# A graph attention layer: capping the first rows on another engine, and two chunks of x on another DMA queue

### Which function is being tuned?

```python
h = x @ W
s1 = h @ a[:128, 0]
s2 = h @ a[128:, 0]
e = leaky_relu(s1[:, None] + s2[None, :], 0.2)
att = softmax(where(adj > 0, e, -1e12), axis=1)
z = x + elu(att @ h)
out = (z - mean(z)) / sqrt(var(z) + 1e-5)     # per row
```

### Which lines change?

ScalarE's queue takes the second and the fourth chunk of x (`x_c1` ahead of the identity matrix, `x_c3` behind it); SyncE's queue keeps `x_next` and `x_c2`. The second unit of `adj` is loaded in two halves with a semaphore each, as the first unit was. GpSimd writes `early_r` limited to `CUT` into a new tile, `early_cut`; VectorE no longer limits `early_r` in place, and reads `early_cut` from the third step on. ScalarE scales `y` of steps 2 and 3 behind the mask of each, not ahead of both.

```diff
--- before.py
+++ after.py
@@ -126,6 +126,7 @@
         early_f_bias = sb("early_f_bias", [P, 1])
         early_q = sb("early_q", [P, EARLY])
         early_r = sb("early_r", [P, ROWS])
+        early_cut = sb("early_cut", [P, ROWS])
         early_sums = sb("early_sums", [P, TILES, YS])
         log_drop = sb("log_drop", [P, 1])
         drop = sb("drop", [P, 1])
@@ -231,7 +232,7 @@
         w_landed = sem("w_landed")
         ident_landed = sem("ident_landed")
         xT_landed = [sem(f"xT_landed{c}") for c in range(len(PIECES))]
-        first_adj = [sem("first_adj0"), sem("first_adj1")]
+        first_adj = [sem(f"first_adj{k}") for k in range(HALVED)]
         adj_landed = [sem(f"adj_landed{s}") for s in range(ADJ_RING)]
         x_landed = [sem("x_landed0"), sem("x_landed1")]
         stored = [sem("stored0"), sem("stored1")]
@@ -336,15 +337,12 @@
         @block.sync
         def _(sp):
             sp.dma_start(weights[:], packed).then_inc(w_landed, 16)
-            for i, piece in ((1, x_next), (2, x_c1)):
+            for i, piece in ((1, x_next), (3, x_c2)):
                 lo, hi = PIECES[i]
                 sp.dma_start(xT[:, lo:hi], piece).then_inc(xT_landed[i], 16)
-            for i, piece in ((3, x_c2), (4, x_c3)):
-                lo, hi = PIECES[i]
-                sp.dma_start(xT[:, lo:hi], piece).then_inc(xT_landed[i], 16)
-            for k in range(PAIR):
-                sp.dma_start(adj_ring[:, 0, k], adj[0][:, k]).then_inc(first_adj[k], 16)
-            for s in range(1, ADJ_RING):
+            for k in range(HALVED):
+                sp.dma_start(adj_ring[:, k // PAIR, k % PAIR], adj[k // PAIR][:, k % PAIR]).then_inc(first_adj[k], 16)
+            for s in range(HALVED // PAIR, ADJ_RING):
                 sp.dma_start(adj_ring[:, s], adj[s]).then_inc(adj_landed[s], 16)
             sp.wait_ge(first_mask, PAIR + 1)
             with sp.Fori(1, CHUNKS * TURNS) as turn:
@@ -388,6 +386,9 @@
                 cols = slice(c * ROWS, (c + 1) * ROWS)
                 pool.dma_start(r[:, cols], r_line[:, cols].broadcast_to([P, ROWS])).then_inc(r_landed[c - 1], 16)
 
+            for half, cols in enumerate(HALVES):
+                pool.wait_ge(r_raw, half + 1)
+                nc.gpsimd.tensor_scalar(early_cut[:, cols], early_r[:, cols], CUT, None, ALU.min).then_inc(r_ready, 1)
             spread_y(3)
             spread_y(4)
             pool.wait_ge(r_rows_ready, 1)
@@ -472,7 +473,9 @@
         @block.scalar
         def _(act):
             act.dma_start(xT[:, 0:HALF], x_head).then_inc(xT_landed[0], 16)
+            act.dma_start(xT[:, ROWS:2 * ROWS], x_c1).then_inc(xT_landed[2], 16)
             act.dma_start(ident[:], identity).then_inc(ident_landed, 16)
+            act.dma_start(xT[:, 3 * ROWS:4 * ROWS], x_c3).then_inc(xT_landed[4], 16)
             act.wait_ge(consts_set, 1)
 
             nc.scalar.activation(table_junk[:], eps_col[:], ACT.Exp)
@@ -536,8 +539,6 @@
             scale_y(0).then_inc(y_ready, 1)
             first_rows(1)
             scale_y(1).then_inc(y_ready, 1)
-            scale_y(2).then_inc(y_ready, 1)
-            scale_y(3).then_inc(y_ready, 1)
 
             def mask(s, landed):
                 act.wait_ge(adj_landed[s], landed)
@@ -557,12 +558,13 @@
                 nc.scalar.activation(exp_h[:, cols], h_new[:, cols], ACT.Exp).then_inc(exp_ready, 1)
 
             for k in range(PAIR):
-                act.wait_ge(adj_landed[1], 16)
+                act.wait_ge(first_adj[PAIR + k], 16)
                 m = nc.scalar.activation(mask_ring[:, 1, k], adj_ring[:, 1, k], ACT.Relu, scale=OPEN)
                 if k == 0:
                     m.then_inc(second_mask, 1)
                 else:
                     m.then_inc(mask_ready, 2)
+                scale_y(PAIR + k).then_inc(y_ready, 1)
             mask(2, 16)
             first_y(1)
             mask(3, 16)
@@ -604,7 +606,7 @@
 
             def adj_count(turn, s):
 
-                return turn * 16 if s == 0 else turn * 16 + 16
+                return turn * 16 if s < HALVED // PAIR else turn * 16 + 16
 
             def turn_of_masks(turn, exp_of=None, between=None):
                 for s in range(BODY):
@@ -738,7 +740,8 @@
             def weigh_piece(k, cols):
 
                 m = mask_ring[:, k // PAIR, k % PAIR, cols]
-                return nc.vector.scalar_tensor_tensor(p_ring[:, k, cols], early_r[:, cols], early_q[:, k:k + 1], m, ALU.max, ALU.min)
+                rows = early_r if k < PAIR else early_cut
+                return nc.vector.scalar_tensor_tensor(p_ring[:, k, cols], rows[:, cols], early_q[:, k:k + 1], m, ALU.max, ALU.min)
 
             dve.wait_ge(early_qf_ready, 1)
             dve.wait_ge(first_mask, 1)
@@ -759,8 +762,6 @@
                     dve.wait_ge(mask_ready, 2)
                 for half, cols in enumerate(HALVES):
                     if k == PAIR:
-                        dve.wait_ge(p_ready, PAIR)
-                        nc.vector.tensor_scalar(early_r[:, cols], early_r[:, cols], CUT, None, ALU.min).then_inc(r_ready, 1)
                         dve.wait_ge(r_ready, half + 1)
                     weigh_piece(k, cols).then_inc(p_ready if half else piece_ready, 1)
 
@@ -856,7 +857,7 @@
                     dve.wait_ge(qf_ready, 1)
                     dve.wait_ge(late_r_ready, 1)
                 if k < EARLY:
-                    weigh(early_r[:], k, early_q[:, k:k + 1])
+                    weigh(early_cut[:], k, early_q[:, k:k + 1])
                 else:
                     weigh(r[:, 0:ROWS], k, q[:, k:k + 1])
                 if k == HALVED:
```

### What did one profiled run look like?

How to read it: one execution, slowest core, us unless ns; L and a number is a source line. 1 busy time by engine, 2 the same in 40 slices (tenths; PEclk the granted TensorE clock), 3 DMA queues, 4 the chain that set the end, 5 groups by cost and what they waited for, 6 DMA issues and landing times.

```text
span 250.4 us, 5506 instructions
## 1 busy us (share of the span) xinstructions
PE 243.6 (97%) x2147; PEld 240.7 (96%) x2147; DVE 217.3 (87%) x350; ACT 150.7 (60%) x142; POOL 61.5 (25%) x55
## 2 busy tenths in 40 slices
PE   8999999999999999999999999999999999999991
PEld 5999999999999999999999999999999999999991
DVE  0489999999999999997679999996769999997874
ACT  5699989996863096576454844484563853530352
POOL 0003025699004915100005005000004005100252
PEclk9999999999999999999999999999999999999998
DMA  7999999999999389999988696989988494200011
GB/s 222 384 425 397 423 381 355 402 406 424 421 427 428 153 293 432 397 427 428 394 317 315 241 386 242 332 318 412 325 339 285 154 407 188 84 3 0 0 55 33
DMA packets 12723, 75.46 MB, mean 301 GB/s; under 512 B 1424, under 2 KB 2464, under 8 KB 4640
## 3 DMA queue, kind: packets, MB, share of 16 engines
q1 hardware_dynamic: 10944, 69.61, 70.5%
q0 software_dynamic: 1472, 5.26, 5.7%
q10 hardware_dynamic: 288, 0.33, 0.4%
HBM read 73.08 MB, written 2.11 MB: 300 GB/s over the span
## 4 chain that ended last, share of the span: by engine, by line
PE 89%; DVE 4%; issue 2%; POOL 2%; ACT 2%; DVEq 0%; POOLq 0%
PE ps L1064 85%; PE ps L1011 2%; PE ps L1001 1%; DVE p_ring L741 1%; POOL rstd L463 1%; DVE resid L969 1%; ACT exp_h L659 1%; DVE stats L977 1%; DVE part_sum L963 0%; ACT res L668 0%; POOL minus_mean L459 0%; PE ps L1003 0%; DVE moments L981 0%; ACT early_r L520 0%; POOL var_eps L458 0%
## 5 line engine op out<-in xcount | busy, mean ns | idle before, releaser
L1064 PE MATMUL ps<-y,p_ring 128*128 128x129 f32 (+1 forms) x1984 | 223.9, 275 | 0.3 <-DVE p_ring L741 0.3
L1064 PEld LDWEIGHTS ps<-y,p_ring 128*128 128x128 f32 x1984 | 222.6, 192 | 0.9 <-issue 0.4
L736 DVE SCALAR_TENSOR_TENSOR p_ring<-r,q,mask_ring 128x1024 f32<-128x1024 f32 x108 | 140.8, 1350 | 13.3 <-PE ps L1064 13.1
L544 ACT ACTIVATE mask_ring<-adj_ring 128x2048 bf16<-128x2048 int32 x62 | 117.8, 1909 | 55.4 <-DVE p_ring L736 45.1
L426 POOL TENSOR_TENSOR h_new<-num,scale 128x1024 f32<-128x1024 f32 x3 | 14.4, 4796 | 79.9 <-issue 64.6
L381 POOL TENSOR_TENSOR y<-y 128x512 f32<-128x512 f32 x5 | 10.1, 2034 | 30.8 <-ACT y L532 20.4
L736 DVE SCALAR_TENSOR_TENSOR p_ring<-early_r,early_q,mask_ring 128x1024 f32<-128x1024 f32 x12 | 16.3, 1395 | 0.0
L557 ACT ACTIVATE exp_h<-h_new 128x1024 f32<-128x1024 f32 x3 | 3.2, 1057 | 16.5 <-POOL h_new L426 16.5
L654 ACT ACTIVATE open_h<-ps 128x128 f32<-128x128 f32 (+1 forms) x6 | 1.8, 306 | 13.7 <-DVE floored L947 13.7
L435 POOL TENSOR_SCALAR var_eps<-moments 128x8 f32<-128x8 f32 x3 | 3.5, 1156 | 22.8 <-DVE moments L840 22.8
L1011 PE MATMUL ps<-weights,xT 128*128 128x130 f32 x64 | 8.6, 283 | 0.0
(11 more groups left out here) (117 smaller groups left out, 102.9 us busy)
## 6 DMA issues: line engine op xcount, KB each, us to landing
adj_ring<-adj SPq DMA_DIRECT2D x63, 1024.0 KB, 7.2
x_sb<-x_rows POOLq DMA_DIRECT2D x4, 512.0 KB, 7.0
xT<-x_c SPq DMA_DIRECT2D x3, 512.0 KB, 6.2
r<-r_dram POOLq DMA_DIRECT2D x3, 512.0 KB, 4.4
out<-res POOLq DMA_DIRECT2D x3, 512.0 KB, 6.7
adj_ring<-adj SPq DMA_DIRECT2D x2, 512.0 KB, 8.5
out<-res SPq DMA_DIRECT2D x5, 64.0 KB, 1.6
xT<-x_head ACTq DMA_DIRECT2D x1, 256.0 KB, 3.8
```

Of the source, the lines that this page charges most:

```text
L544: nc.scalar.activation(mask_ring[:, s], adj_ring[:, s], ACT.Relu, scale=OPEN).then_inc(mask_ready, 1)
L736: nc.vector.scalar_tensor_tensor(p_tile, rows, q_col, m, ALU.max, ALU.min).then_inc(p_ready, 1)
L1064: m = nc.tensor.matmul(sums_of(c, k, n)[:, 0:YW], p_of(c, k)[:, n * P:(n + 1) * P], y_tile, start=(first and slot == 0), stop=True, skip_g ...
```

### How fast was the old version?

| | before |
|---|---|
| time, median of 3 runs | 252.57 us (251.6 to 253.16) |
| profiled execution: its time, its span in the trace | 252.25 us, 250.4 us |
| PE busy | 243.6 us (97%) |
| DVE busy | 217.3 us (87%) |
| ACT busy | 150.7 us (60%) |
| POOL busy | 61.5 us (25%) |
| DMA moved | 75.46 MB, mean 301 GB/s |
| chain that ended last: PE, DVE, the rest | 89%, 4%, 7% |

### Did it help?

New time over old: 1.0033, so close to no change.

The changed kernel takes 253.04 us (median of 21 runs, 252.76 to 254.8) against 252.16 us for the kernel before (21 runs beside it, 251.6 to 253.44). The ratio is 1.0033, with a 95% interval of 1.0019 to 1.0047: slower, by 0.5 to 1.2 us.

The account below looks back on a forecast made before the run. The prediction took TensorE to set the pace from about 20 us on. Minus 0.55 us for the cuts plus 0.2 us for the start took 0.35 us off 252.57 us: 252.2 us, range 251.1 to 253.2.

Parts of the forecast that it names:

- TensorE sets the pace from 20 us on: Main stage: TensorE never idles from about 20 us, so earlier gains move the end equally; at most 0.85 us.
- The two cuts that leave VectorE: First steps: VectorE's two cuts of early_r, 0.43 and 0.42 us, make TensorE wait; moving them gains 0.55 of 0.85 us.
- when GpSimd would be done: First steps: GpSimd, 1.7 us per half, finishes cut early_r near 16.3 us, before VectorE asks at 17.03 us.
- The later identity: Start: identity behind 512 KB moves ScalarE's cast from 5.45 us to about 7 or 8 us; charged 0.2 us.
- The later scalings of y: First steps: the two y scalings fit between the halves of the masks and shift nothing on the path.
- Net 0.35 us faster: Whole kernel: minus 0.55 plus 0.2, or 0.35 us off 252.57 us.
- The strongest way to the other side: Start: second chunk of x and identity land late, pushing scores, exponentials and first step back over 1.3 us; 253.3 us.

### Why was the prediction wrong?

The main cause of the loss is the order on the DMA queue: it made TensorE's broadcast of the scores, and with it the whole stage behind, 0.65 us late. The identity matrix, now behind 512 KB of x, reaches ScalarE 2.5 us later (its cast began at 7.94 us, before at 5.45 us), and ScalarE runs in order, so a sum over x and the copy of h wait behind that cast although neither needs the identity. TensorE's broadcast of the scores needs the copy. With only the transfers moved, TensorE was ready at 9.69 us and stood idle for 0.74 us, and the kernel took 253.81 us, 1.0068 of the kernel before, part of which came from a later collision of GpSimd with VectorE; with the transfers left as they were and all the rest of the change in place it took 252.28 us, 0.9994 of the kernel before. And with the queues as changed but the sum put ahead of the cast, the ratio fell from 1.0033 to 1.0005. The gain that was to outweigh this did not come: GpSimd's new work beside VectorE took back 0.63 us of the 0.72 us that the change saved there.

Point by point:

- *TensorE sets the pace from 20 us on, and whatever happens earlier moves the end by as much.* Right. TensorE is busy for all of the 215 us from 25 to 240 us in both traces, and its stream ends 0.57 us later in the changed one (245.52 against 244.95 us).
- *The two cuts that leave VectorE give back 0.55 us.* As a price of the two cuts this was near: without a limit on any engine, the way from the broadcast to the end of the stream is 0.72 us shorter than before. As a forecast of the change it failed, because the step took VectorE's other instructions to keep their times. GpSimd's two instructions ran from 13.62 to 16.77 us, beside VectorE's first instructions: a piece of weights stretched from 0.75 to 1.02 us and a mask from 0.42 to 0.71 us; with GpSimd's limit left out they were 0.75 and 0.42 us again. That took back 0.63 of the 0.72 us, as the same way shows with GpSimd's limit and without it. The prediction had worked out when GpSimd would be done (16.3 us; it was 16.77) and that VectorE would not wait for it, both rightly, and had not asked what VectorE does meanwhile.
- *The later identity costs 0.2 us.* The mechanism was right and so was the cast's new place ("about 7 or 8 us", 7.94 measured); the size was wrong. The rows of before give the way from the cast to the broadcast. The copy of h had 1.19 us of idle ahead of it, and its second part ended at 9.06 us, 0.63 us before TensorE's broadcast at 9.69 us:

```profile
8.68 0.38 ACT L504 COPY y<-ps 128x256 f32<-128x256 f32 x1
```

  So 1.82 us of delay were free. A cast at 7 to 8 us, 1.55 to 2.55 us late, costs 0 to 0.73 us by this; the 0.2 us charged fits a cast near 7.5 us. It came at 7.94 us, near the end for shared transfers (the prediction put them at 2.6 us): 2.49 - 1.19 - 0.63 leaves 0.67 us, and the broadcast was 0.65 us late. In that trace only part of it can be seen as idle time, 0.17 us: TensorE's tiles of h were late as well, since the engine's pace doubled about 1 us later there. With only the transfers moved the pace had doubled by then (6 matmuls from 5.5 to 6 us), so this part is taken for chance and not for a work of the change; that is an inference, which no run tests. These are windows of half a microsecond, first before, then after:

```profile
5.50:6.00 0.50, 0.50 (x4) 0.50 (x4) 0.00 (x0) 0.50 (x2) 0.00 (x0) 1.00 1.17 336
6.00:6.50 0.50, 0.50 (x7) 0.50 (x6) 0.00 (x0) 0.50 (x1) 0.00 (x0) 1.00 0.89 336
6.50:7.00 0.50, 0.50 (x7) 0.50 (x6) 0.00 (x0) 0.30 (x2) 0.00 (x0) 1.00 0.94 385
```

```profile
5.50:6.00 0.50, 0.50 (x3) 0.50 (x4) 0.00 (x0) 0.00 (x0) 0.00 (x0) 1.00 1.03 410
6.00:6.50 0.50, 0.50 (x5) 0.50 (x4) 0.00 (x0) 0.00 (x0) 0.00 (x0) 1.00 1.03 407
6.50:7.00 0.50, 0.50 (x5) 0.50 (x5) 0.00 (x0) 0.00 (x0) 0.00 (x0) 1.00 1.08 419
```

  TensorE starts 4, 7 and 7 matmuls before and 3, 5 and 5 after, with the same granted clock in the column (1.00). With only the transfers moved, and with GpSimd's limit left out, the tiles were done sooner, and the broadcast still began at 10.43 and 10.53 us, so the identity sets that moment whether the tiles are early or not. The same sum gives 0.75 and 0.85 us for these two, and they were 0.74 and 0.84 us late.
- *The later scalings of y shift nothing on the path.* Right as far as the traces show: from the start of VectorE's first piece to that of its fourth it took 3.05 us before, and 3.05 us with these scalings moved and GpSimd's limit left out.
- *Net 0.35 us faster.* The terms as measured in the trace: 0.65 us later at the broadcast, then 0.63 us lost to GpSimd's neighbourhood and 0.72 us gained without VectorE's cuts; 0.65 + 0.63 - 0.72 = 0.56, and the stream ended 0.57 us later. The timed loss, 0.33%, is 0.83 us (0.5 to 1.2). The other 0.27 us is a term that the prediction did not have: the time of an execution exceeds the span of its trace by 1.85 us on average in the kernel before and by 2.12 us in the changed one. It came with the changed code and not with the moved transfers (1.83 us with these alone, 2.13 us with all the rest); its cause stays open. That 253.04 us lies within the stated 251.1 to 253.2 us is owed to the width of the range, for the direction was wrong.
- *The strongest way to the other side: chunk, identity and first step late by over 1.3 us, 253.3 us.* The way was the right one and half as long; the gain set against it was missing as well. The second chunk of x itself was not late in the changed kernel: TensorE went from the eighth to the ninth tile of h without a wait.

On GpSimd's work beside VectorE the Trainium skill, page "SBUF — State Buffer", section "SBUF: two separate sides", says that VectorE and GpSimd share one pair of ports to the on-chip memory, held as a lock for a whole instruction by whichever begins first, and that the other is then blocked fully; an instruction of VectorE with two inputs from that memory needs the pair against one of GpSimd that reads it. The traces agree that the two collide, and that it goes away with GpSimd's instruction. They do not show a full exclusion here: VectorE's first piece began 0.15 us after GpSimd's first instruction, lay wholly within GpSimd's 3.15 us, and took 0.27 us longer.

On the transfers moved to a second queue the Trainium skill, page "DMA: Bandwidth & Descriptors", section "Issuing engines are not separate DMA queues", says that transfers started by different engines run on the same 16 DMA engines and interleave, and that several issuing engines save issue time only. The traces agree: a second queue moved hardly more (370 GB/s against 354 GB/s from 5 to 10 us) and settled anew who waits behind whom.

### What carries over to other kernels?

When a transfer is put ahead of a small one on a queue, follow the small one's reader and then everything that stands behind that reader in its engine's program; the delay less the idle times on that way is the cost. Once it was known when the small one landed, this came out to 0.02 us in three traces here; the landing itself was the uncertain part. Work given to GpSimd is not free because GpSimd is idle: price the instructions of VectorE that will run beside it. And where an engine waits for late data, first try to put work that does not need them ahead of the wait: one swap in ScalarE's program gave back 0.28%. When a loss in time is larger than the loss in the trace, compare time less span over all runs: here 0.27 us of 0.83 us stood there.

### What was not expected of the hardware?

- How much VectorE lost beside GpSimd differed from pair to pair. Beside GpSimd's tensor_scalar (1.59 us for 512 columns) a piece of 512 columns took 0.27 to 0.33 us longer; beside GpSimd's tensor_tensor (1.33 us), started 0.34 us ahead of it, a step of 1024 columns took 2.07 us and not 1.28 us. Where VectorE started first, as in the kernel before, it kept its 1.28 us and GpSimd took 1.97 us.
- A transfer on one of two busy queues can lose far more than the half microsecond by which it is issued later. With the second chunk of x issued at 1.67 us and not at 1.16 us on ScalarE's queue, TensorE's ninth tile began at 9.60 us, after a wait of 1.71 us for it; in the changed kernel it began at 7.87 us without one (one trace of each).
